# Graph attention and aggregation on one core: scores and both products of X leave PSUM on ScalarE, GpSimd adds the bias, the queues are ordered anew

**Profile.** How to read it: one execution, slowest core, us unless ns; L and a number is a source line. 1 busy time by engine, 2 the same in 40 slices (tenths; PEclk the granted TensorE clock), 3 DMA queues, 4 the chain that set the end, 5 groups by cost and what they waited for, 6 DMA issues and landing times.

```text
span 449.2 us, 8081 instructions
## 1 busy us (share of the span) xinstructions
PE 406.2 (90%) x2542; PEld 361.6 (80%) x2542; DVE 349.7 (78%) x949; ACT 244.3 (54%) x519; POOL 275.0 (61%) x462
## 2 busy tenths in 40 slices
PE   6899999999999999999999999999999999999751
PEld 5788888888889888888888888889888888888641
DVE  2667888888889888888888888788888888787742
ACT  3446566655555666555556655554666555556330
POOL 1154567666666676666667766666676666666543
PEclk9899999999999999999999999999999999999987
DMA  8835434434342444344334433343344322310001
GB/s 221 151 62 89 84 82 88 91 83 88 70 86 64 88 95 88 81 77 84 74 79 86 95 83 83 72 92 68 78 94 88 82 57 56 72 47 26 23 23 47
DMA packets 150329, 35.91 MB, mean 80 GB/s; under 512 B 132240, under 2 KB 149776, under 8 KB 150288
## 3 DMA queue, kind: packets, MB, share of 16 engines
q1 hardware_dynamic: 149040, 34.23, 35.9%
q10 hardware_dynamic: 1248, 1.18, 0.9%
HBM read 27.00 MB, written 8.39 MB: 79 GB/s over the span
## 4 chain that ended last, share of the span: by engine, by line
PE 53%; DVE 16%; ACT 10%; issue 10%; DVEq 4%; POOL 2%; POOLq 2%; DMA 1%; SPq 1%
PE go_ps L668 20%; PE vh_ps L668 19%; PE e_ps L668 10%; DVE g_lo L427 5%; ACT xwx L347 5%; DVE bn L458 4%; DVEq L459 4%; ACT g_hi L290 4%; DVE mv L461 3%; PE ta_ps L676 3%; PE u_ps L700 2%; DMA adjs<-in_adj 1%; POOLq L223 1%; SPq L161 1%; POOL res L259 1%
## 5 line engine op out<-in xcount | busy, mean ns | idle before, releaser
L219 POOL TENSOR_TENSOR ln_shift<-mv,minus_one 128x2 f32<-128x2 f32 x64 | 12.5, 196 | 92.1 <-DVE mv L461 91.9
L290 ACT ACTIVATE u_hi<-u_ps 128x512 fp32r<-128x512 f32 x32 | 19.2, 600 | 81.8 <-DVE scores L560 81.8
L427 DVE TENSOR_TENSOR g_lo<-go_ps,g_hi 128x256 fp32r<-128x256 f32 x64 | 27.1, 424 | 40.9 <-ACT g_hi L290 40.2
L215 POOL TENSOR_TENSOR v_lo<-v,v_hi 128x512 fp32r<-128x512 f32 x32 | 41.4, 1294 | 27.5 <-ACT v_hi L290 27.5
L215 POOL TENSOR_TENSOR et_lo<-et,et_hi 128x512 fp32r<-128x512 f32 x32 | 41.4, 1293 | 18.9 <-ACT et_hi L290 18.9
L347 ACT ACTIVATE xwx<-go_ps 128x256 f32<-128x256 f32 x64 | 24.5, 382 | 50.1 <-PE go_ps L668 50.1
L222 POOL TENSOR_TENSOR ln_rstd<-ln_var,minus_half 128x2 f32<-128x2 f32 x64 | 44.3, 692 | 9.4 <-issue 0.4
L668 PE MATMUL go_ps<-g_lo,at_hi 128*128 128x258 f32 x128 | 28.3, 302 | 23.0 <-DVE g_lo L427 23.0
L458 DVE BATCH_NORM_STATS2 bn<-y 128x6 f32<-128x256 f32 x128 | 47.0, 410 | 0.2 <-issue 0.2
L668 PE MATMUL vh_ps<-w_lo,xt_hi 128*128 128x512 f32 x128 | 42.9, 417 | 0.2 <-DVE v L581 0.2
L668 PEld LDWEIGHTS go_ps<-g_lo,at_hi 128*128 128x128 f32 x128 | 19.4, 188 | 29.3 <-issue 29.3
(11 more groups left out here) (97 smaller groups left out, 1199.4 us busy)
## 6 DMA issues: line engine op xcount, KB each, us to landing
x<-in_x SPq DMA_DIRECT2D x32, 256.0 KB, 3.0
adjs<-in_adj SPq DMA_DIRECT2D x128, 64.0 KB, 2.5
result<-res SPq DMA_DIRECT2D x32, 256.0 KB, 2.1
xs<-in_x SPq DMA_DIRECT2D x120, 64.0 KB, 2.5
wk<-in_L_gnn_Wk ACTq DMA_DIRECT2D x2, 256.0 KB, 7.1
wcat<-in_L_gnn_W SPq DMA_DIRECT2D x1, 512.0 KB, 5.2
bk<-in_L_gnn_bk SPq DMA_DIRECT2D x1, 384.0 KB, 6.7
wv<-in_L_gnn_Wv ACTq DMA_DIRECT2D x1, 256.0 KB, 3.7
```

The lines of the kernel that those rows point to most:

```text
L215: nc.gpsimd.tensor_tensor(dst, src, hi.bitcast(f32), ALU.subtract).then_inc(finished, 1)
L290: nc.scalar.activation(dst, src, ACT.Copy).then_inc(finished, 1)
L427: nc.vector.tensor_tensor(dst, src, hi.bitcast(f32), ALU.subtract).then_inc(finished, 1)
```

**Starting point.**

| | before |
|---|---|
| time, median of 3 | 451.76 us |
| the profiled execution: its time, its span | 450.99 us, 449.2 us |
| TensorE (PE) busy | 406.2 us, 90% |
| VectorE (DVE) busy | 349.7 us, 78% |
| GpSimd (POOL) busy | 275.0 us, 61% |
| ScalarE (ACT) busy | 244.3 us, 54% |
| PE's wait for VectorE's g_lo, before the ag product | 23.0 us, 31 times |
| ScalarE's wait for VectorE's scores | 81.8 us, 32 times |
| GpSimd's wait for VectorE's first or second statistics | 91.9 us, 34 times |
| mean granted TensorE clock, as a share of full speed | 0.987 |

**Reference program.**

```python
# X, A: one graph of x and adj, 256 x 256 each
Xw = X @ Wv + bv
e = leaky_relu((Xw @ aw[:d, 0])[None, :] + (Xw @ aw[d:, 0])[:, None] + ab[0], 0.2)
W = A * exp(e)
T = W / (sum(W, axis=-1) + 1e-12)
H, Xk = 0, X
for k in range(3):
    H = H + Xk @ Wk[k] + bk[k]
    Xk = T @ Xk
x1 = layernorm(X + relu(H))
agg = (A @ x1) / maximum(sum(A, axis=-1), 1e-6)
out = layernorm(x1 + relu(concat([x1, agg], axis=2) @ W1.T))
```

**Change tried.**

- The sums of the scores move from VectorE to ScalarE, where one `Identity` activation adds half of the constant to both columns. ScalarE's rounding of u no longer waits for VectorE.
- ScalarE copies X W1 and X W0 out of PSUM in one instruction of 128 x 1024 (before: 128 x 512, X W1 alone); GpSimd then adds the bias to X W0 in SBUF (before: VectorE, out of PSUM). The eu product, which overwrites that PSUM, now waits for ScalarE's copy.
- The steady orders of the four engines and of the loads change. VectorE's transpose of the adjacency runs two graphs ahead.
- For the first graphs, VectorE computes the low halves that GpSimd computed (w2, et of graphs 0 and 1, v of graph 0).
- Four transfers (x of graph 0 and the three matrices of Wk) stand at the front of the sync queue; two of these were on ScalarE's queue. There, aw is issued ahead of wv.

```diff
 # GpSimd
+            def add_bias(c):
+
+                if here(c):
+                    gp.wait_ge(a_xw, done(c))
+                    nc.gpsimd.tensor_tensor(xw[:, c % 2, :, D:2 * D], xw[:, c % 2, :, D:2 * D],
+                                            bias[:, None, :].broadcast_to([P, NB, D]), ALU.add).then_inc(g_xw0, 1)
...
             def iteration(k):
-                low_at(k - 2)
-                low_xt(k + 1)
                 low_e(k)
                 deviation_first(k - 1)
                 normalise_second(k - 3)
                 low_v(k)
+                add_bias(k)
+                low_xt(k + 2)
+                low_at(k)
 # ScalarE
-            def copy_xw1(c):
+            def copy_xw(c):
                 if here(c):
                     act.wait_ge(p_vh, done(c))
-                    nc.scalar.activation(xw1[:], vh_ps[:, :, 0:D], ACT.Copy).then_inc(a_xw1, 1)
+                    nc.scalar.activation(xw[:, c % 2], vh_ps[:], ACT.Copy).then_inc(a_xw, 1)
+
+            def score_sums(c):
+
+                if here(c):
+                    act.wait_ge(p_u, done(c))
+                    nc.scalar.activation(scores[:], u_ps[:, :, D:D + COLS], ACT.Identity,
+                                         bias=score_half[:]).then_inc(a_scores, 1)
...
             def high_u(c):
                 if here(c):
-                    act.wait_ge(v_scores, done(c))
+                    act.wait_ge(p_u, done(c))
                     high(u_hi[:, c % 2, :, 0:D], u_ps[:, :, 0:D], a_u)
...
             def iteration(k):
                 exponentials(k)
-                copy_xw1(k)
+                high_at(k - 1)
                 high_e(k)
+                copy_xw(k)
+                high_g(k - 2, 0)
+                score_sums(k + 1)
+                high_u(k + 1)
                 high_xt(k + 2)
-                high_g(k - 2, 0)
-                high_u(k + 1)
                 high_g(k - 2, 1)
-                high_at(k - 1)
                 normalise_first(k - 1)
                 high_v(k)
                 high_x1(k - 1)
 # VectorE
             def iteration(k):
                 degree_inverse(k - 3)
-                transpose_adj(k)
                 aggregate(k - 3)
                 low_x1(k - 2)
                 second_sum(k - 3)
                 edge_weights(k)
-                add_bias(k)
+                second_statistics(k - 3)
                 hops(k - 1)
-                transpose_x(k + 3)
                 first_sum(k - 1)
+                first_statistics(k - 1)
                 low_g(k - 2, 0)
-                first_statistics(k - 1)
-                second_statistics(k - 3)
-                score_sums(k + 1)
+                transpose_adj(k + 2)
+                low_u(k + 1)
                 low_g(k - 2, 1)
-                low_u(k + 1)
                 row_inverse(k)
                 inner_hop(k)
+                transpose_x(k + 3)
...
             score_columns()
             low_first_xt(0)
+            dve.wait_ge(a_w, W2)
+            low(w2_lo[:, :, 0:D], wk[:, 2], w2_hi[:, :, 0:D], v_w)
             dve.wait_ge(a_w, W2_COLS)
             low(w2_lo[:, :, D:D + COLS], w2s[:], w2_hi[:, :, D:D + COLS], v_w)
-            transpose_adj(0)
+            score_constant()
 # TensorE
             def iteration(k):
-                transpose_x1(k - 2)
                 vh_product(k)
                 ev_product(k - 1)
                 go_product(k - 2, 0)
                 u_product(k + 1)
                 go_product(k - 2, 1)
                 eu_product(k)
+                broadcast_si(k + 1)
                 ag_product(k - 2)
-                broadcast_si(k + 1)
+                transpose_x1(k - 1)
```

More of the change, by code:

```diff
@@ L19, in build @@
     NATURAL = 2
+    DVE_LOW = 2
     STEADY = 3
@@ L68, in build @@
         et_hi, et_lo = sb("et_hi", [P, 2, NB, N], f32r), sb("et_lo", [P, 2, NB, N], f32r)
-        xw1, xw0 = sb("xw1", [P, NB, D]), sb("xw0", [P, 2, NB, D])
+        xw = sb("xw", [P, 2, NB, 2 * D])
         v = sb("v", [P, NB, D])
@@ L93, in build @@
         score_scratch = sb("score_scratch", [P, 6, D])
-        const_parts, score_const = sb("const_parts", [P, 3]), sb("score_const", [P, COLS])
+        const_parts, score_const, score_half = sb("const_parts", [P, 2]), sb("score_const", [P, 1]), sb("score_half", [P, 1])
         minus_half, minus_one, ln_eps = sb("minus_half", [P, NB]), sb("minus_one", [P, NB]), sb("ln_eps", [P, NB])
@@ L122, in build @@
         W2, W2_COLS, W1, W0, WX, WA = range(1, 7)
-        g_w, v_w = sem("g_w"), sem("v_w")
-        v_cols, v_parts, v_const = sem("v_cols"), sem("v_parts"), sem("v_const")
+        v_w = sem("v_w")
+        v_cols, v_parts, v_const, v_half = sem("v_cols"), sem("v_parts"), sem("v_const"), sem("v_half")
         v_bias01, v_bias = sem("v_bias01"), sem("v_bias")
@@ L130, in build @@
         a_xt, a_at, a_u, a_z, a_exp, a_e = sem("a_xt"), sem("a_at"), sem("a_u"), sem("a_z"), sem("a_exp"), sem("a_e")
-        a_xw1, a_v, a_x1, a_x1t, a_g = sem("a_xw1"), sem("a_v"), sem("a_x1"), sem("a_x1t"), sem("a_g")
-        v_xt, v_at, v_scores, v_u, v_e = sem("v_xt"), sem("v_at"), sem("v_scores"), sem("v_u"), sem("v_e")
-        v_xw0, v_sum, v_inv, v_v = sem("v_xw0"), sem("v_sum"), sem("v_inv"), sem("v_v")
+        a_xw, a_scores, a_v, a_x1, a_x1t, a_g = sem("a_xw"), sem("a_scores"), sem("a_v"), sem("a_x1"), sem("a_x1t"), sem("a_g")
+        v_xt, v_at, v_u, v_e = sem("v_xt"), sem("v_at"), sem("v_u"), sem("v_e")
+        v_elo, v_vlo = sem("v_elo"), sem("v_vlo")
+        v_sum, v_inv, v_v = sem("v_sum"), sem("v_inv"), sem("v_v")
         v_h, v_y1, v_mv1 = sem("v_h"), sem("v_y1"), sem("v_mv1")
@@ L136, in build @@
         v_o, v_y2, v_mv2 = sem("v_o"), sem("v_y2"), sem("v_mv2")
-        g_xt, g_at, g_e, g_v, g_ln1, g_res = sem("g_xt"), sem("g_at"), sem("g_e"), sem("g_v"), sem("g_ln1"), sem("g_res")
+        g_xt, g_at, g_e, g_v, g_xw0 = sem("g_xt"), sem("g_at"), sem("g_e"), sem("g_v"), sem("g_xw0")
+        g_ln1, g_res = sem("g_ln1"), sem("g_res")
         block = ctx.enter_context(nc.Block())
@@ L169, in iteration, with load_wk @@
             def iteration(k):
-                load_adj_tiles(k + 2)
+                load_x(k + 1)
+                load_adj_tiles(k + 4)
+                store(k - 3)
                 load_x_tiles(k + 5)
-                load_x(k + 1)
-                store(k - 3)
+            def load_wk(i):
+                sp.dma_start(wk[:, i], wk_in[i].rearrange("(b p) d -> p b d", p=P)).then_inc(s_wk[i], 16)
             load_x(0)
-            sp.dma_start(wk[:, 2], wk_in[2].rearrange("(b p) d -> p b d", p=P)).then_inc(s_wk[2], 16)
+            load_wk(2)
+            load_wk(1)
+            load_wk(0)
+            load_adj_tiles(0)
             load_x(1)
-            load_adj_tiles(0)
+            load_x_tiles(2)
             sp.dma_start(bk[:], bk_in.rearrange("(one k) d -> one k d", one=1).broadcast_to([P, 3, D])).then_inc(s_bk, 16)
-            load_x_tiles(2)
+            load_adj_tiles(1)
             sp.dma_start(wcat[:], w1_in.rearrange("(b p) f -> p b f", p=P)).then_inc(s_wcat, 16)
-            load_adj_tiles(1)
             load_x_tiles(3)
@@ L185, in _ @@
             load_x_tiles(4)
-            load_x(2)
             load_adj_tiles(3)
@@ L189, in _ @@
             load_adj_tiles(4)
+            load_x(2)
             load_x_tiles(6)
+            load_x_tiles(7)
+            load_adj_tiles(5)
             load_x(3)
-            load_x_tiles(7)
+            load_adj_tiles(6)
             for k in range(STEADY, GRAPHS + 3):
@@ L269, in iteration @@
                 low_v(k)
-            gp.wait_ge(a_w, W2)
-            low(w2_lo[:, :, 0:D], wk[:, 2], w2_hi[:, :, 0:D], g_w)
-            low_e(0)
+                add_bias(k)
+                low_xt(k + 2)
+                low_at(k)
             low_xt(2)
+            gp.wait_ge(v_bias, 1)
+            add_bias(0)
             low_at(0)
-            low_v(0)
-            low_e(1)
+            add_bias(1)
             deviation_first(0)
@@ L281, in _ @@
             low_e(2)
+            low_at(1)
             deviation_first(1)
             low_v(2)
+            low_xt(4)
+            add_bias(2)
+            low_at(2)
             for k in range(STEADY, GRAPHS + 3):
@@ L290, in high @@
                 nc.scalar.activation(dst, src, ACT.Copy).then_inc(finished, 1)
+            act.dma_start(aw[:], aw_in.rearrange("(h d) one -> one h d", d=D).broadcast_to([P, 2, D])).then_inc(s_wv, 16)
             act.dma_start(wv[:], wv_in.rearrange("(b p) d -> p b d", p=P)).then_inc(s_wv, 16)
-            act.dma_start(aw[:], aw_in.rearrange("(h d) one -> one h d", d=D).broadcast_to([P, 2, D])).then_inc(s_wv, 16)
-            act.dma_start(wk[:, 1], wk_in[1].rearrange("(b p) d -> p b d", p=P)).then_inc(s_wk[1], 16)
-            act.dma_start(wk[:, 0], wk_in[0].rearrange("(b p) d -> p b d", p=P)).then_inc(s_wk[0], 16)
             act.dma_start(bv[:], bv_in.rearrange("(one d) -> one d", one=1).broadcast_to([P, D])).then_inc(s_const_in, 16)
```

(111 more changed lines are left out.)

**Effect.** Run time went down by 6.8%.

The changed kernel takes 420.55 us (median of four runs, 419.39 to 423.0), against 452.12 us for the kernel before, measured beside it: a ratio of 0.932, 95% interval 0.926 to 0.938, faster by 31.6 us. That is under the low end of the range (424 us): the direction and the place of the gain were forecast, its size was not. The profiled execution took 419.78 us, with a span of 417.7 us, 31.5 us shorter than the one of before.

What follows compares the result with a forecast made beforehand. The prediction took TensorE to bound the loop: 21 us from the steady graphs, 1 us from the start and nothing from the end, so 451.8 - 22 = 429.8; it predicted 430 us, between 424 and 440.

Steps and rivals of the forecast that it cites:

- the loop's term: Steady loop: 29 graphs at 0.8 us are 23 us, lowered to 21 us because the slack was too thin to trust.
- TensorE bounds the loop, and the stop costs 0.8 us per graph: Steady loop: the stop before ag, 0.64 to 0.66 us idle, priced at 0.8 us with the pipeline's refilling.
- The stop vanishes wholly, yet 2 us were taken off for thin slack: At ag: about 0.2 us of slack, not trusted for all 29 graphs, so 21 us instead of 23.
- The score broadcast ahead of ag only adds slack: TensorE's steady order: the score broadcast, now ahead of ag, gives another 0.2 us.
- Together, the loop: Steady graphs: 21 us gained in sum, a graph taking about 12.1 us instead of 12.91.
- GpSimd has room for the bias, and VectorE's lighter load matters: Loop: GpSimd gets 1.3 us more per graph, 9.9 us busy, inside 12.1; VectorE's load falls by bias and scores.
- The end stays as it is: Last graphs: a chain of dependent steps that stays, with no gain counted.
- The start gives 1 us: First graphs: constant and first scores no longer behind the adjacency's transpose, VectorE takes a low half of w2; 1 us gained.
- The low half of w2 on VectorE: Start: VectorE takes it over ahead of the first product, set against the start's gain, which was put at 1 us net.

**Why the prediction was wrong in size and right in place.**

The main cause of the gain: TensorE, which bounds the kernel, stopped once per graph ahead of the product of the adjacency (ag), because ScalarE could not round u, nor work on the last intermediate result g behind it, until VectorE had formed two tiny score columns, and these stood in VectorE's queue behind two rounds of layer-norm statistics. With the scores alone moved to ScalarE, and nothing else of the change, the kernel took 427.4 us against 451.1 us. With the scores left on VectorE and only placed ahead of one round of statistics, it took 427.7 us. With the whole change, but the scores back on VectorE behind a transpose, it took 438.3 us instead of 420.6 us, and a stop of 0.35 us ahead of ag was back.

The step that failed is the size of the loop's term. The forecast added 21 us for the steady graphs, 1 us for the start and nothing for the end, 22 us in all; the two profiled executions differ by 26.9, 1.6 and 3.0 us, 31.5 us in all. The 5.9 us that the loop's term lacked are these: 2.2 us taken off 29 graphs at 0.8 us for slack too thin to trust, which was there each time; 0.7 us because some graphs of the kernel before were longer than the one priced (1.4 us in all, while 28 graphs show the gain and not 29); 2.7 us from the place of the score broadcast, whose time was put at nothing; and 0.3 us for all else.

**TensorE bounds the loop, and the stop costs 0.8 us per graph: right.** With the scores alone moved a graph takes 12.11 us instead of the usual 12.91, and the 0.8 us contain the idle time (0.65 us) and 0.15 us more: a pair of products counts as busy for 0.40 us, but the next one starts 0.24 us behind it where nothing has to be waited for.

**The stop vanishes wholly, yet 2 us were taken off for thin slack: wrong.** It vanished in all 28 graphs. The slack in the changed kernel is indeed only some 0.12 us, but every graph repeats the same order with the same durations (all 28 took 11.98 to 12.00 us), so a slack that holds once held each time. Some graphs of the kernel before were also longer than the one that was priced: the first interval between two ag products took 13.91 us, two others 13.19 and 13.24 us.

**The score broadcast ahead of ag only adds slack: wrong.** The prediction gave it 0.2 us of slack and no time. It does make the slack: with the broadcast behind ag, ag starts 0.15 us after the last low half of g ends, as closely as where TensorE has to wait for it, and ahead of ag it starts 0.27 us after. It also takes 0.10 us off each graph: with the broadcast alone put back behind ag, a graph takes 12.09 us instead of 12.00, 2.7 us in all, and the kernel 424.6 us. Of the 0.10 us, 0.08 stand at the two small transposes, which take 0.13 to 0.14 us between eu and ag and 0.22 us behind ag; the rest is that ag, with no slack left, starts 0.26 us behind the last pair of eu and not 0.24. Why the transposes are cheaper there, no run shows.

**Together, the loop: 21 us forecast, 26.9 us measured.** 23.9 us come with the scores alone, 2.7 us with the place of the broadcast; these two leave 0.3 us for everything else, and the first interval alone differs by that (12.30 us with the scores alone moved, 11.98 us in the changed kernel).

**GpSimd has room for the bias, and VectorE's lighter load matters: half right.** GpSimd's busy time rose to 309.7 us (317 forecast) and no stop of TensorE in the loop came from it. But the lighter VectorE gave nothing in the loop: with the bias back on VectorE a graph takes the same 12.00 us. That kernel took 425.8 us because its first graphs are slower: its first ag comes 5.9 us later, 3.0 us of them at the eu product of graph 0, which stands behind the sum of the bias and VectorE's pass, the rest later in its start.

**The end stays as it is: wrong, 3.0 us, of which 1.3 are the clock.** The last three intervals and the tail took 11.53, 10.91, 10.03 and 10.35 us before, and 10.44, 10.32, 8.72 and 10.33 us after. In the first two intervals the new orders are seen; in the second the stop ahead of ag falls from 2.15 to 1.30 us. The first, in the kernel before, timeline: the second half of g is rounded, then its low half waits behind the second statistics.

```profile
416.08 0.38 ACT L290 ACTIVATE g_hi<-go_ps 128x256 fp32r<-128x256 f32 x1
...
416.42 0.72 DVE L458 BATCH_NORM_STATS2 bn<-y 128x6 f32<-128x256 f32 x2
...
417.37 0.39 DVE L427 TENSOR_TENSOR g_lo<-go_ps,g_hi 128x256 fp32r<-128x256 f32 x1
...
417.91 0.48 PE L668 MATMUL go_ps<-g_lo,at_hi 128*128 128x258 f32 x2 [0.69 <-DVE g_lo L427]
```

The changed kernel, the same place: the statistics come much earlier, and the low half follows at once.

```profile
387.35 0.38 ACT L310 ACTIVATE g_hi<-go_ps 128x256 fp32r<-128x256 f32 x1
...
387.76 0.43 DVE L458 TENSOR_TENSOR g_lo<-go_ps,g_hi 128x256 fp32r<-128x256 f32 x1 [0.29 <-ACT g_hi L310]
...
388.33 0.48 PE L693 MATMUL go_ps<-g_lo,at_hi 128*128 128x258 f32 x2
```

From rounding to ag it is 1.83 us before and 0.98 after. The two kernels in which only the scores were moved, or placed earlier, keep intervals of 11.50 and 10.93 us, and the four that keep the new orders but undo the place of the scores, the bias, the broadcast or the load queues have 10.44 to 10.65 us in the first. So this 1.7 us belongs to the other orders; that rests on the traces, and no run changed this order alone. The third interval is the clock: the profiled execution of before ran its last go product at a lower granted clock. Windows of the kernel before:

```profile
433.00:438.00 5.00, 4.47 (x12) 3.03 (x12) 1.36 (x6) 1.07 (x4) 0.65 (x3) 0.66 0.08 29
```

The kernels with the scores alone moved or placed earlier take 8.60 us there at full clock, so 1.3 us of the profile's difference is the clock. Whether the change has a part in it is open: over its runs the mean granted clock of the kernel before was 0.978 to 0.990, that of the changed kernel 0.993, 0.993, 0.994 and, in its slowest run (423.0 us), 0.985.

**The start gives 1 us: nearly right, 1.6 us.** With the load queues of before put back into the changed kernel it took 421.0 us and the first ag came 0.5 us later; so the transfers in front give at most 0.5 us, and these through the clock (below). Most is the order in which VectorE and ScalarE work: ScalarE rounded the first u at 13.53 us instead of 14.98, where it had waited 4.29 us for scores that stood in VectorE's queue behind a transpose, two low halves and the constant. No run changed this order alone, and the changed kernel also gives TensorE fewer filler products, which only keep it busy, ahead of its first real one (8 for 12). The low half of w2 on VectorE did not cost what it was feared to: the first product starts at 9.88 us instead of 10.19. In the kernel before, VectorE's multiplication for the score columns ran beside GpSimd's low half of w2 and took three times as long as the one ahead of it:

```profile
7.67 0.42 DVE L434 SCALAR_TENSOR_TENSOR score_scratch<-wv,aw 128x256 f32<-128x256 f32 x1
7.93 1.19 POOL L215 TENSOR_TENSOR w_lo<-wk,w_hi 128x512 fp32r<-128x512 f32 x1 [6.27 <-ACT w_hi L290]
...
8.01 1.39 DVE L434 SCALAR_TENSOR_TENSOR score_scratch<-wv,aw 128x256 f32<-128x256 f32 x1
```

In the changed kernel GpSimd is idle there and the slowest of the four takes 0.43 us. But VectorE's low half of v of graph 0, which the change moved to it, meets the same in the changed kernel:

```profile
23.54 1.30 POOL L225 TENSOR_TENSOR at_lo<-at,at_hi 128x512 fp32r<-128x512 f32 x1
...
24.29 1.10 DVE L458 TENSOR_TENSOR v_lo<-v,v_hi 128x512 fp32r<-128x512 f32 x1
```

With the bias back on VectorE the same instruction ran while GpSimd was idle, and took 0.68 us. The Trainium skill's page "GPSIMD Engine Reference", section "1. Specifications", says that GpSimd shares its SBUF interfaces with VectorE and contends with VectorE instructions that have two SBUF inputs. The traces agree: the two slow instructions read wv and aw, and v and its high half, all in SBUF, and took 1.39 us instead of 0.42 and 1.10 us instead of 0.68. In the loop each of VectorE's long instructions has at least one of its inputs in PSUM, or only one input, and GpSimd's further pass stretched none.

**What to carry to other kernels.**

Where the bounding engine stops once per round, follow the chain behind the stop to the smallest instruction in it and ask what stands ahead of that in its queue: here a 0.13 us instruction waited behind two rounds of statistics, and swapping two lines gave three quarters of a change of many parts. Once the slack was there, taking a pass off an engine that does not bound gave nothing in the loop; the hand-written start has its own chain and is priced by itself. Put short, independent work of the bounding engine between two of its long products, and price the last rounds, where the queues stand open, as well as the steady one.

**What the runs showed of the hardware.**

- The place of two transposes of 128 columns in TensorE's stream changes what they cost: 0.13 to 0.14 us between eu and ag, 0.22 us between ag and the x1 transposes, all at a granted clock of 1.00.
- The granted clock after a stop differs with the case. With the load queues of before in the changed kernel, TensorE idled for 3.30 us ahead of the first product, the granted clock was 0.67 from 8 to 12 us, and the products ran at 1.2 GHz for a time, 0.63 us for a pair of 258 columns; with four transfers in front it idled for 1.03 us, the clock stayed at 1.00, and a pair took 0.40 us. So x landing 1.9 us earlier did not make the start shorter but 0.5 us longer: TensorE's filler products, issued to keep it busy, stand behind the transposes of x and ended at 6.52 us instead of 8.84. Near the end, a stop of 2.12 us was followed by a drop in the profile of before (0.66 from 433 to 438 us), and the same stop of 2.12 us by none in the kernel with two lines swapped. The Trainium skill's page "TensorE: Matmul & The Clock Gate", section "Part 1: The HAM clock gate", says of the slow products at a kernel's start that their number varies between runs of one kernel. No run here shows that of the start by itself; the mean granted clock of whole runs of the kernel before varied too, from 0.978 to 0.990.
- An instruction of VectorE with two inputs in SBUF took 1.39 us instead of 0.42, and another 1.10 us instead of 0.68, when it started while a GpSimd instruction of 128 x 512 was running.
- Four transfers in front of the others made x of graph 0 land later: its first transpose starts at 6.02 us, instead of 4.10 with two of them on another queue.
